# Two buffers for decay rows and decays, and ScalarE's exponentials in other places, in a gated delta rule layer on eight cores

## What was changed

Items get two buffers for rows and for decays, picked by the item's parity: prefix items keep `gm` and `dec`, full items use `pt[2]` and `pt[0]`, two members of the ring of product buffers that no full item uses (full items have odd numbers, and the ring is indexed by the number modulo 4). Row loads and masks are issued one item sooner, with a semaphore for each buffer. ScalarE's exponentials wait for the systems of the item before the last one, and only those of full items wait for the products. In ScalarE's order of a round, the full item's eight exponentials leave its own half and stand where the prefix item's last six stood and just behind, and six of the prefix item's go to the very start of the round. The long first and last parts of the program keep ScalarE's order.

```diff
+        gms, decs = (gm, pt[2]), (dec, pt[0])
...
             def load_rows(a):
-                need(sp, S["d_ready"], a.n * NU)
+                need(sp, S["d_ready"], (a.n - 1) * NU)
                 row = a.half * KH + a.k
-                sp.dma_start(gm[:, :, :].rearrange("p u i -> p (u i)"),
-                             g_scr[row:row + 1, :].to_broadcast([P, NU * C])).then_inc(S["rows_in"], 16)
+                sp.dma_start(gms[a.p][:, :, :].rearrange("p u i -> p (u i)"),
+                             g_scr[row:row + 1, :].to_broadcast([P, NU * C])).then_inc(rows_in[a.p], 16)
...
# SyncE, slot
-                if f2 is not None and f2.n + 1 < ITEMS:
-                    load_rows(Item(f2.n + 1))
+                if f2 is not None:
+                    load_rows(Item(f2.n + 2))
...
                 if p1 is not None:
-                    load_rows(Item(p1.n + 1))
+                    load_rows(Item(p1.n + 2))
...
# GpSimd, slot
-                if f2 is not None and f2.n + 1 < ITEMS:
-                    mask_rows(Item(f2.n + 1))
+                if f2 is not None:
+                    if f2.f == 0:
+                        mask_rows(i2)
+                    mask_rows(Item(f2.n + 2))
...
                 if p1 is not None:
-                    mask_rows(Item(p1.n + 1))
+                    mask_rows(Item(p1.n + 2))
...
# ScalarE
             def decay(a, h, lo, hi):
-                need(act, S["lt_ready"], a.n * NC)
-                need(act, S["pt_ready"], a.f * NC)
+                need(act, S["lt_ready"], (a.n - 1) * NC)
+                if a.full:
+                    need(act, S["pt_ready"], a.f * NC)
                 for c in range(lo, hi):
                     u = unit(h, c)
-                    act.activation(dec[:, u, :], gm[:, u, :], ACT.Exp, bias=scalar_of(a, LOG_COL, c, h)
+                    act.activation(decs[a.p][:, u, :], gms[a.p][:, u, :], ACT.Exp, bias=scalar_of(a, LOG_COL, c, h)
                                    )._wait_ge(S["rows_masked"], a.n + 1).then_inc(S["d_ready"], 1)
...
             def slot(p, f, p1, f1, p2, f2, p3, f3, f4):
 
+                if p is not None:
+                    decay(p, 0, 0, 2)
+                    decay(p, 0, 2, 4)
+                    decay(p, 1, 0, 2)
                 if p2 is not None:
                     rest_values(p2, 2)
                 if f3 is not None:
                     o_square(f3, 3, 0)
                 if p is not None:
-                    decay(p, 0, 0, 2)
+                    decay(p, 1, 2, 4)
...
                 if p is not None:
                     first_tap(p, 1)
-                    decay(p, 0, 2, 4)
-                    decay(p, 1, 0, 2)
+                if f is not None:
+                    decay(f, 0, 0, 2)
+                    decay(f, 0, 2, 4)
...
                     first_tap(p, 3)
-                    decay(p, 1, 2, 4)
+                if f is not None:
+                    decay(f, 1, 0, 2)
                 if f3 is not None:
                     flush(f3, 3)
+                if f is not None:
+                    decay(f, 1, 2, 4)
...
                 if f is not None:
                     first_tap(f, 0)
-                    decay(f, 0, 0, 2)
                     raw_rows(f, 1)
...
                 if f is not None:
-                    decay(f, 0, 2, 4)
                     tanh(f, 0)
...
-                if f is not None:
-                    decay(f, 1, 0, 2)
-                if f2 is not None:
                     o_square(f2, 2, 1)
...
                     for e in range(2, 4):
                         k_square(f, e)
-                    decay(f, 1, 2, 4)
                     q_square(f, 1)
```

More of the change, by code:

```diff
@@ L278, in adaln_block @@
         ln_stats ln_eps ln_rstd hn_ready ht_psum ht_ready ba_done ab_ready thb_ready abs_ready aexp_ready
-        aln_ready g_ready g_mul cum_done exp_ready beta_ready cum_rows rows_copied cum_cols col_ready rows_out rows_in rows_masked
+        aln_ready g_ready g_mul cum_done exp_ready beta_ready cum_rows rows_copied cum_cols col_ready rows_out rows_in0 rows_in1 rows_masked
         x1_half x1_ready gate_done up_done th_ff ff_half ff_ready down_done down_half out_ready out_stored
@@ L291, in adaln_block @@
         wa_in, wc_in = [S["wa0"], S["wa1"]], [S["wc0"], S["wc1"]]
+        rows_in = [S["rows_in0"], S["rows_in1"]]
         def slots(slot, first=0):
@@ L427, in tail @@
                 solved_back(i25)
-                load_rows(i28)
+                load_rows(i29)
                 diagonals_in(i25)
@@ L432, in tail @@
                 solved_back(i26)
-                load_rows(i29)
+                load_rows(i30)
                 load_wa(i30)
@@ L437, in tail @@
                 solved_back(i27)
-                load_rows(i30)
+                load_rows(i31)
                 load_wa(i31)
@@ L443, in tail @@
                 solved_back(i28)
-                load_rows(i31)
                 load_wc(i29)
@@ L469, in head @@
                 blocks_out(i0)
+                load_rows(i2)
             head()
@@ L541, in mask_rows @@
             def mask_rows(a):
-                pool.affine_select(out=gm[:, :, :], in_=gm[:, :, :], compare_op=ALU.is_ge, fill=LOG_MIN,
+                pool.affine_select(out=gms[a.p][:, :, :], in_=gms[a.p][:, :, :], compare_op=ALU.is_ge, fill=LOG_MIN,
                                    base=0, pattern=[[0, NU], [1, C]], channel_multiplier=-1
-                                   )._wait_ge(S["rows_in"], a.n * 16 + 16).then_inc(S["rows_masked"], 1)
+                                   )._wait_ge(rows_in[a.p], (a.m + 1) * 16).then_inc(S["rows_masked"], 1)
             def save_tail(a):
@@ L661, in tail @@
                 scaled(i23, 2)
-                mask_rows(i28)
+                mask_rows(i29)
                 first_columns(i28)
@@ L677, in tail @@
                 gated(i25, 0)
-                mask_rows(i29)
+                mask_rows(i30)
                 gates(i25, 1)
@@ L689, in tail @@
                 gated(i25, 3)
-                mask_rows(i30)
+                mask_rows(i31)
                 norm(i25, 3)
@@ L701, in tail @@
                 start_solver(i30)
-                mask_rows(i31)
                 gated(i27, 1)
@@ L1546, in systems @@
                 dve.scalar_tensor_tensor(out=both(lt[s.l], c), in0=kkm[:, c, :].unsqueeze(1).to_broadcast([P, 2, C]),
-                                         scalar=nrk2[:, c:c + 1], in1=both(dec, c), op0=ALU.mult, op1=ALU.mult
+                                         scalar=nrk2[:, c:c + 1], in1=both(decs[s.p], c), op0=ALU.mult, op1=ALU.mult
                                          )._wait_ge(S["kkm_ready"], n + 1).then_inc(S["lt_ready"], 1)
```

## What the kernel has to compute

```python
mixed_qkv = causal_conv1d(hidden @ W_qkv, conv_w, conv_b)      # 4 taps
mixed_qkv = mixed_qkv * sigmoid(mixed_qkv)                      # q, k: 16 heads, v: 32 heads, 128 wide
beta = sigmoid(hidden @ W_b)
g = -exp(A_log) * softplus(hidden @ W_a + dt_bias)

def step(state, inp):                                           # over 1024 positions
    q_t, k_t, v_t, g_t, b_t = inp
    state = state * jnp.exp(g_t)[..., None, None]
    kv_pred = jnp.einsum('bhk,bhkv->bhv', k_t, state)
    delta = b_t[..., None] * (v_t - kv_pred)
    state = state + jnp.einsum('bhk,bhv->bhkv', k_t, delta)
    return state, jnp.einsum('bhk,bhkv->bhv', q_t, state)

out = (rmsnorm(core) * gamma * sigmoid(hidden @ W_z)) @ W_out
```

## Baseline

| | |
|---|---|
| time, median of 3 runs | 985.74 us (985.07 to 1001.13) |
| the profiled execution's own time | 974.93 us |
| its span on the slowest core | 973.4 us (cores 962.0 to 973.4) |
| PE busy | 903.7 us, 93%, 10804 matmuls |
| VectorE busy | 796.9 us, 82% |
| ScalarE busy | 757.8 us, 78% |
| GpSimd busy | 395.3 us, 41% |
| granted TensorE clock in the steady part | 1.00 |
| row loads `gm<-g_scratch` | 32, 4.1 us from issue to landing (median) |
| chain that ended last | PE 50%, ACT 28%, issue 12%, DVE 6% |

### One profiled run, no edit

The page is one execution under the profiler, slowest core; times in us unless marked ns, Lnnn a source line. Parts: engine busy times, 40 slices in busy tenths (PEclk is TensorE's granted clock), DMA queues, the critical chain, the costliest instruction groups (busy, mean ns, idle before and its releaser), DMA issues.

```text
span 973.4 us, 32750 instructions; the slowest of 8 cores (962.0 to 973.4 us)
## 1 busy us (share of the span) xinstructions
PE 903.7 (93%) x10804; PEld 651.6 (67%) x10804; DVE 796.9 (82%) x2004; ACT 757.8 (78%) x2436; POOL 395.3 (41%) x636
## 2 busy tenths in 40 slices
PE   5867899999999999999999999999999999898898
PEld 3544567676666767677767666676676677676687
DVE  3597989998898988898888989898988989783442
ACT  2676888898888888888889898888888898775420
POOL 2132134544444545354444444445544443533500
PEclk9866999999999999999999999999999999999988
DMA  5123333323242433232323323242333222225000
GB/s 167 50 78 68 89 66 71 80 64 87 54 100 45 82 74 67 62 84 67 89 63 66 87 64 88 45 102 54 67 84 66 66 63 67 36 30 181 7 0 22
DMA packets 185173, 68.18 MB, mean 70 GB/s; under 512 B 172816, under 2 KB 173328, under 8 KB 184752
## 3 DMA queue, kind: packets, MB, share of 16 engines
q1 hardware_dynamic: 183712, 65.31, 29.2%
q10 hardware_dynamic: 1296, 0.79, 0.3%
HBM read 54.79 MB, written 7.08 MB: 64 GB/s over the span
## 4 chain that ended last, share of the span: by engine, by line
PE 50%; ACT 28%; issue 12%; DVE 6%; DMA 2%; POOL 1%; ACTq 1%; SPq 0%; DVEq 0%; POOLq 0%
PE pb L2227 11%; PE y L2301 5%; PE x_ L2377 4%; PE x_ L2402 4%; PE x_ L2414 4%; ACT cv_th L835 4%; PE pb L2250 3%; ACT dec L843 3%; PE pb L2273 2%; ACT tmpq L932 2%; ACT us_end L942 2%; ACT cv_th L847 2%; ACT raw L831 2%; ACT squares_o L954 2%; PE pb L2820 2%
## 5 line engine op out<-in xcount | busy, mean ns | idle before, releaser
L1504 DVE SCALAR_TENSOR_TENSOR cv_th<-raw,conv_par,cv_th 128x512 f32<-128x512 f32 x336 | 253.4, 762 | 39.6 <-ACT cv_th L835 30.0
L2227 PE MATMUL pb<-ht,wa 128*128 128x512 f32 (+1 forms) x512 | 243.1, 578 | 3.7 <-ACT vs L881 2.6
L2227 PEld LDWEIGHTS pb<-ht,wa 128*128 128x128 f32 x512 | 91.1, 199 | 41.6 <-issue 34.8
L942 ACT ACTIVATE us_end<-x_,sca 128x128 f32<-128x128 f32 x224 | 71.1, 376 | 46.8 <-PE x_ L2402 46.4
L591 POOL TENSOR_TENSOR gt<-ob,sg 128x256 f32<-128x256 f32 x64 | 56.4, 881 | 92.7 <-PE v_ L2296 90.5
L831 ACT ACTIVATE raw<-pb 128x512 f32<-128x512 f32 x112 | 66.5, 593 | 34.0 <-PE pb L2227 33.6
L835 ACT ACTIVATE cv_th<-pb,conv_par 128x512 f32<-128x512 f32 x112 | 87.7, 783 | 2.8 <-PE pb L2227 1.7
L843 ACT ACTIVATE dec<-gm,table 128x128 f32<-128x128 f32 x256 | 87.2, 406 | 3.0 <-DVE lt L1546 2.1
L597 POOL TENSOR_SCALAR ssq<-ssq 128x2 f32<-128x2 f32 x64 | 26.4, 412 | 137.1 <-ACT squares_o L954 136.3
L1632 DVE SCALAR_TENSOR_TENSOR rn<-x_,table,vs 128x128 f32<-128x128 f32 x224 | 69.6, 339 | 14.0 <-PE x_ L2377 11.8
L2414 PE MATMUL x_<-us_end,ktok 128*128 128x256 f32 x224 | 72.8, 406 | 8.6 <-ACT us_end L942 6.4
(11 more groups left out here) (201 smaller groups left out, 2062.3 us busy)
## 6 DMA issues: line engine op xcount, KB each, us to landing
wa<-w_qkv SPq DMA_DIRECT2D x32, 512.0 KB, 4.9
gm<-g_scratch SPq DMA_DIRECT2D x32, 512.0 KB, 4.1
wc<-w_c SPq DMA_DIRECT2D x16, 512.0 KB, 4.4
l_scratch<-lt SPq DMA_DIRECT2D x128, 32.0 KB, 1.8
t16t<-t_scratch SPq DMA_DIRECT2D x32, 128.0 KB, 2.4
minv<-turned SPq DMA_DIRECT2D x128, 32.0 KB, 2.0
blocks<-l_scratch SPq DMA_DIRECT2D x64, 32.0 KB, 2.3
t_scratch<-tinv SPq DMA_DIRECT2D x64, 32.0 KB, 2.1
```

What stands on the lines that cost most here:

```text
L942: act.activation(us_end[:, h, :], X[:, (2 + h) * P:(3 + h) * P], ACT.Copy, scale=sca[c.r][:, e:e + 1])._wait_ge(S["w_done"], n * NC + j + ...
L1504: dve.scalar_tensor_tensor(out=cv[:, i, :], in0=raw[:, i, TAIL - j:TAIL - j + TOK], scalar=conv_par[:, a.k, i, j:j + 1], in1=cv[:, i, :], ...
L2227: last = mm(PB[i % 2][:, 0:tokens.stop - tokens.start], wa[a.p][:, k, i * P:(i + 1) * P], ht[a.half][:, k, tokens], start=(k == 0), stop=( ...
```

## Expected

ScalarE was taken to bound the full item's half of each round, TensorE the other half. Fourteen rounds at a likeliest gain of 1.0 us give 14 us: 985.7 - 14 = 972 us, range 960 to 986.

## On the chip

Run time went down by 0.92%.

The changed kernel took 980.25 us (median of 4 runs) against 985.4 us for the kernel before; the ratio is 0.9908, interval 0.9879 to 0.9936. Two of the four runs of the changed kernel (984.24 and 1078.45 us) were slowed by a lower clock; they stand in the median but not in the ratio. In a second comparison, on a chip on which the kernel before took 973.47 us, it took 967.48 us, ratio 0.994, interval 0.9906 to 0.9974. So it is faster by 6 to 9 us, 0.6 to 0.9%, where 14 us (1.4%) were forecast; that is within 2%, the outcome that was given a chance of 0.73.

A forecast was written before the change was run, and what follows sets the result against it.

The forecast's parts named there:

- The buffers give little by themselves: New row and decay buffers: remove little by themselves, as all 256 exponentials waited 3.0 us in the whole run.
- The stretch bounded by ScalarE: Full item's convolution: ScalarE has no hole, busy 15.39 of 15.60 us, and the chain of waits goes through it.
- Six exponentials fit the hole: Prefix item's six, ahead of the residual products: about 1.8 us of work fits ScalarE's 1.77 us wait for TensorE.
- The last pair: Two more moved exponentials fall near 496.64 us, where ScalarE waited 0.94 us.
- The gain of a round, 0.6 to 1.5 us, likeliest 1.0: Each steady round: of 1.8 us of exponentials on the chain, 0.6 to 1.5 us saved, 1.0 likeliest.
- The sum: Whole kernel: fourteen rounds give 14 us, so 985.7 - 14 = 972 us.
- the ends: Head and tail of the run: stay nearly as they are.
- The way to the other side: Six exponentials miss the hole and hold up the recurrence 1.8 us: 8 us lost, 994 us; slower had chance 0.05.

## Afterwards

### Why the prediction was right in direction and too large in size

**Main cause.** The kernel got faster because six exponentials, 1.8 us of ScalarE, left the stretch of a round in which ScalarE had no hole (busy for 15.39 of 15.60 us; two more left the part just behind it), and because six that were moved to the start of the other half fell into a wait for TensorE. A round went from 52.44 to 52.08 us, and nearly all of it came from that stretch, 15.41 to 15.06 us (from ScalarE's first projection copy of the full item to its copy `ktok`). It got no faster than that because TensorE's own queue of the same stretch is nearly as long as ScalarE's was: with the full items' exponentials left out altogether a round of the changed kernel still takes 51.88 us, but with 0.86 us of TensorE's work left out it takes 51.22 us, 0.87 us less.

**The buffers give little by themselves: right, with a correction.** The prediction said so from a wait of 3.0 us ahead of all 256 exponentials. With ScalarE's old order and everything else changed the kernel took 974.3 us against 973.47 (ratio 0.9996, interval 0.998 to 1.0012). In the steady rounds the buffers only make the new order possible. Where the loop ends they do give something: 1.2 of those 3.0 us of waits stood in its last interval, which went from 53.1 to 51.8 us with the buffers alone.

**The stretch bounded by ScalarE: right, with a correction.** The chain went through ScalarE there, and the move took it off: its share of the whole chain fell from 28% to 17%, in an execution at full clock. But TensorE was close behind. Taking the same 0.86 us of matmuls out of the kernel before shortened its round by 0.44 us: the part ahead of ScalarE's stretch of the chain came off, the part within it did not.

**Six exponentials fit the hole: right.** The prediction set 1.8 us of work against a wait of 1.77 us that ScalarE spent ahead of the copies of a residual product (`us_end`). After the change ScalarE's waits at those copies fell from 30.9 to 5.3 us (from 200 to 750 us of the trace). With the six put behind that pair of copies, a round took 53.08 us, 1.0 us more, and the kernel 982.48 us against 973.47 (ratio 1.0087). The place was worth more than the relief. The last pair, set against a wait of 0.94 us, filled a part of it: 0.35 us of the wait were left.

**The gain of a round, 0.6 to 1.5 us, likeliest 1.0: wrong.** It is 0.36 us. Three pairs of exponentials hold ScalarE for 1.8 us, and that length was said to stand on the chain and was taken, with a discount by guess, for what a round would save. The chain's own pieces of them are shorter, 0.27, 0.58 and 0.34 us, 1.19 us together. And only the distance to the next limit can be saved. The prediction named TensorE's order as a next limit but didn't work out how near it was, and set TensorE's busy time aside because it issued only 126 matmuls. That busy time gave a bound: 14.85 of 15.60 us leaves 0.75 us at the most, less than the 1.0 us that was forecast, and after the change the same matmuls were busy for 14.77 of 15.20 us. In the chain after, TensorE's pieces run without a hole of more than 0.7 us from 464.69 to 479.07 us.

**The sum.** Between the profiles of the kernel before and of the changed kernel at full clock, twelve steady rounds give 4.5 us, and the last interval of the loop 1.7 us (53.1 to 51.4). Together that is near the 6.0 us of the second comparison (973.47 to 967.48). So the ends didn't quite stay as they were: the prediction put nothing there, and over a quarter of the gain came from the last interval, 1.3 us of it with the buffers alone. Why the first comparison shows 9 us (ratio 0.9908) stays open, the more so as both executions of the changed kernel that count there had a lower mean clock on some or all cores (0.954 to 0.959); the clocks of the kernel before beside them are not known. The forecast of 14 us was 1.5 to 2.3 times what came. That the measured 980.25 us still lies within the stated range of 960 to 986 us is owed to the width of the range, and not to the size of the step that the sum rests on.

**The way to the other side** was a real one: exponentials that miss the hole. It was put at 8 us lost; the kernel with the six behind the copies lost 8 to 9 us against the kernel before. That the two agree is luck: 1.8 us of hold-up less 1.2 us given back a round were assumed, 1.0 and 0.36 us were measured. It didn't happen in the changed kernel, since rows and masks came early (its exponentials waited 0.1 us in all) and the six met the hole.

### What to carry to other kernels

When work leaves an engine that has no hole in a stretch, the gain is the distance to the next engine's queue in that stretch, not the length of the work on the chain; look at what the next engine does there before the sum is made. Its busy time in the stretch bounds the gain (here 15.60 less 14.85, 0.75 us), a count of its instructions doesn't, and the gain can still be smaller (0.35 us), since TensorE also waits within the stretch after the change (for VectorE's `rn`, 0.7 us). In this kernel work that was moved had to stand ahead of the instruction that ends a known wait: behind it, it cost 1.0 us in each round. And look at the ends of a loop by themselves: waits for a single buffer that no steady round shows were worth 1.2 us there.

### What the runs showed of the hardware

The execution profiled of the kernel after has a stretch at a granted clock of 0.81 of full speed, on all eight cores, from about 100 to 210 us, with TensorE busy for nearly all of it (windows, core 6):

```profile
110.00:130.00 20.00, 19.67 (x281) 12.98 (x280) 17.01 (x46) 15.66 (x57) 5.77 (x11) 0.81 0.31 56
...
170.00:190.00 20.00, 20.00 (x223) 13.48 (x222) 15.55 (x41) 16.75 (x50) 8.22 (x15) 0.81 0.35 71
...
220.00:240.00 20.00, 19.62 (x297) 14.48 (x296) 17.68 (x49) 18.25 (x66) 10.91 (x19) 1.00 0.21 48
```

0.81 is neither of the two levels, 1.2 and 2.4 GHz, but lies between them. The kernel before ran the same stretch at 1.00 on the slowest core of its profile. The round that lies wholly in it took 58.26 us and the next, which its end falls into, 56.10 us, where those after it took about 52.1, so some 10 us were lost, more than the whole change gained. A round that loses 19% of TensorE's clock grew by 12% only, so not all of its 52 us scale with that clock. The Trainium skill, "TensorE: Matmul & The Clock Gate", Part 1, tells of a peak-current limiter that takes a whole die to 13/16 of its clock, 0.8125, once several of its cores run dense matmuls, and holds it while the load lasts. The 0.81 on all cores at once agrees with it in size. Its end does not: the clock was back at 1.00 from about 210 us on with TensorE as busy as before (19.62 of 20.00 us), and here the measurement decides. In another execution of the changed kernel (976.27 us) only half of each die's cores had the lower mean, 0.955 to 0.959 against 0.977 to 0.984. No run here shows what set it off. It wasn't in the profiled execution of the second comparison (mean clocks 0.979 to 0.987 against 0.954 to 0.959), and two executions of the kernel before show such means on two of their cores (0.954 to 0.960), so it belongs to the execution and not to the change. Two profiles of a change this small should be compared by rounds at the same clock and not by their spans.
